# A three-factor contraction in two chunks: where the second chunk's first copies and products stand, and in which banks the natural products go

**Profiler page.** One profiled execution on the slowest core, in us unless ns is written; L12 is line 12 of the kernel. 1 busy time (PEld: TensorE's weight loads), 2 busy tenths in 40 slices (PEclk: granted clock), 3 DMA queues, 4 the chain that ended last, 5 costly groups with the idle time before them and its releaser, 6 DMA issues.

```text
span 173.0 us, 3234 instructions
## 1 busy us (share of the span) xinstructions
PE 156.3 (90%) x1372; PEld 122.2 (71%) x1372; DVE 64.5 (37%) x125; ACT 60.5 (35%) x109; POOL 36.5 (21%) x77
## 2 busy tenths in 40 slices
PE   6999999999999900199999999999999999999992
PEld 5643445999999900134388888899999998888881
DVE  0918300576666000649998000037776600000000
ACT  2166686666766200600000000057766752000001
POOL 8991000255444440000000000005550000000000
PEclk9999999999999995559999999999999999999999
DMA  5999999699996599496460000003011005919001
GB/s 173 383 275 313 253 271 326 196 376 291 293 353 210 193 304 346 191 205 148 99 280 0 0 0 4 0 0 97 30 41 27 0 4 106 212 45 331 36 0 61
DMA packets 17422, 28.00 MB, mean 162 GB/s; under 512 B 1984, under 2 KB 10432, under 8 KB 16960
## 3 DMA queue, kind: packets, MB, share of 16 engines
q1 hardware_dynamic: 15360, 25.69, 48.9%
q0 software_dynamic: 2048, 2.10, 4.5%
HBM read 17.30 MB, written 10.49 MB: 161 GB/s over the span
## 4 chain that ended last, share of the span: by engine, by line
PE 71%; SPq 17%; DMA 8%; ACT 1%; issue 1%; POOL 0%; POOLq 0%
PE acc_ps L655 16%; PE t_ps L620 9%; PE acc_ps L659 8%; SPq L215 8%; PE t_ps L598 5%; PE t_ps L630 5%; DMA x<-x_dims 4%; PE te_ps L644 4%; PE acc_ps L669 4%; PE acc_ps L558 3%; PE t_ps L582 3%; SPq L227 3%; PE t_ps L565 2%; SPq L232 2%; PE t_ps L603 2%; PE acc_ps L666 2%
## 5 line engine op out<-in xcount | busy, mean ns | idle before, releaser
L332 POOL DMA_DIRECT2D xb<-x_dims x64 | 32.0, 506 | 93.1 <-PE te_ps L644 92.9
L490 ACT ACTIVATE t<-t_ps 128x512 f32<-128x512 f32 x32 | 19.0, 597 | 46.7 <-PE t_ps L620 46.6
L399 DVE TENSOR_TENSOR z<-x 128x384 f32<-128x384 f32 x16 | 8.9, 559 | 66.1 <-PE t_ps L632 45.8
L620 PE MATMUL t_ps<-xb,z 128*128 128x128 f32 x256 | 32.6, 281 | 0.0
L620 PEld LDWEIGHTS t_ps<-xb,z 128*128 128x128 f32 x256 | 29.9, 191 | 3.1 <-issue 3.1
L655 PE MATMUL acc_ps<-t,v 128*128 128x256 f32 x128 | 28.2, 381 | 0.0
L655 PEld LDWEIGHTS acc_ps<-t,v 128*128 128x128 f32 x128 | 24.2, 190 | 4.2 <-issue 1.0
L412 DVE TENSOR_TENSOR z<-x 128x1024 f32<-128x1024 f32 x16 | 19.5, 1220 | 0.0
L598 PE MATMUL t_ps<-w_sb,w_pairs 128*128 128x512 f32 x12 | 8.2, 842 | 12.2 <-ACT t L497 12.2
L630 PE MATMUL t_ps<-xb,z 128*64 128x64 f32 x256 | 18.3, 225 | 0.0
L632 PE MATMUL t_ps<-xb,z 128*64 128x64 f32 x256 | 18.3, 225 | 0.0
(11 more groups left out here) (72 smaller groups left out, 132.6 us busy)
## 6 DMA issues: line engine op xcount, KB each, us to landing
d_te<-te SPq DMA_DIRECT2D x4, 768.0 KB, 8.1
w_sb<-w SPq DMA_DIRECT2D x8, 256.0 KB, 4.9
x<-x_dims SPq DMA_DIRECT2D x4, 512.0 KB, 8.4
xb<-x_dims POOLq DMA_DIRECT2D x64, 32.0 KB, 4.9
v<-d_row SPq DMA_DIRECT2D x1, 2048.0 KB, 8.7
gram<-d_te SPq DMA_DIRECT2D x2, 1024.0 KB, 5.9
d_row<-te SPq DMA_DIRECT2D x4, 256.0 KB, 3.3
d_flip<-te SPq DMA_DIRECT2D x4, 256.0 KB, 3.2
```

The source lines that it names most:

```text
L332: pool.dma_start(xb[r][rows, b, :, :].rearrange("p g f -> p (g f)"), x_dims[rows, cols])\
L490: act.activation(t1[:, :, at:at + QUAD_B], t1_ps[quad % 3][:, :].rearrange("p (b h) -> p h b", h=FIELDS), ACT.Copy).then_inc(t1_copied, 1)
L620: last = pe.matmul(t1_ps[quad % 3][:, i * P:(i + 1) * P], z1[r][:, g, :], xb[rb][:, :, g, :], start=True, stop=True)
```

**Timings so far.**

- median of 3 runs: 174.46 us (174.41 to 175.17)
- profiled execution, own time: 175.06 us
- profiled execution, span: 173.0 us
- mean granted TensorE clock: 0.961
- TensorE busy: 156.3 us (90%)
- VectorE busy: 64.5 us (37%)
- ScalarE busy: 60.5 us (35%)
- GpSimd busy: 36.5 us (21%)

**Task.**

```
inputs x: (512, 32, 32)   W0: (1024, 128)   W1: (4096, 128)
x1 = x
res = []
for W in (W0, W1):
    z  = einsum('bhd,bmd->bhmd', x, x1).reshape(b, 32 * prev, 32)
    x1 = einsum('bpd,pj->bjd', z, W)
    res.append(x1)
out = sum(concatenate(res, axis=1), axis=-1)      # (512, 256)
```

**Change tried.** On VectorE the products of oct 8 move behind the additions. On ScalarE the copies of x for octs 8 and 9 (the table LATER) move behind the evictions of oct 7. On TensorE natural_ps gets another order, the natural products no longer wait for all evictions at their start, and each of the first seven waits for the last eviction of its own bank (bank_emptied).

```diff
-        natural_ps = t1_ps + t2_ps + [acc_ps[1], te_ps]
+        natural_ps = [acc_ps[1], t1_ps[1], t2_ps[0], t1_ps[2], t1_ps[0], t2_ps[1], te_ps]
...
+        LATER = (CHUNK_OCTS, CHUNK_OCTS + 1)
...
             products(0)
             products(1)
-            for o in range(2, CHUNK_OCTS + 1):
+            for o in range(2, CHUNK_OCTS):
                 products(o)
             for n in range(NATURAL1 + NATURAL2):
                 add_natural(n)
...
             add_extra()
-            for o in range(CHUNK_OCTS + 1, OCTS):
+            for o in range(CHUNK_OCTS, OCTS):
                 products(o)
...
                 copy_te(o)
-                if o + 2 < OCTS:
+                if o + 2 < OCTS and o + 2 not in LATER:
                     copy_x(o + 2)
+                if o + 1 == CHUNK_OCTS:
+                    for later in LATER:
+                        copy_x(later)
...
             def natural_bank(n):
                 if n >= len(natural_ps):
                     pe.wait_ge(natural_added, n - len(natural_ps) + 1)
-                if natural_ps[n % len(natural_ps)] is te_ps:
+                else:
+                    bank_emptied(natural_ps[n])
+                return natural_ps[n % len(natural_ps)]
+
+            def bank_emptied(bank):
+                for k in range(3):
+                    if bank is t1_ps[k]:
+                        pe.wait_ge(t1_copied, max(q for q in range(2 * CHUNK_OCTS) if q % 3 == k) + 1)
+                for k in range(2):
+                    if bank is t2_ps[k]:
+                        pe.wait_ge(t2_copied, max(o for o in range(CHUNK_OCTS) if o % 2 == k) + 1)
+                if bank is te_ps:
                     pe.wait_ge(te_copied, CHUNK_OCTS)
-                return natural_ps[n % len(natural_ps)]
+                if bank is acc_ps[1]:
+                    staged_out(bank)
...
             def natural_products():
                 pe.wait_ge(w_pairs_made, 7)
-                pe.wait_ge(t1_copied, 2 * CHUNK_OCTS)
-                pe.wait_ge(t2_copied, CHUNK_OCTS)
                 for n in range(NATURAL1):
```

More of the change, by code:

```diff
@@ L43, with defer_kernel @@
 HJ = FIELDS * J
-def quads_kernel(nc, x_dims, w0_turned, w0_rows, w1, out):
+def defer_kernel(nc, x_dims, w0_turned, w0_rows, w1, out):
     with ExitStack() as ctx:
@@ L705 @@
     out = nc.dram_tensor("out", (2 * J, BATCH), F32, kind="ExternalOutput").ap()
-    quads_kernel(nc, *args, out)
+    defer_kernel(nc, *args, out)
     result = run_bass_kernel_spmd(nc, [arrays], core_ids=[0])
```

**Outcome.** The kernel now needs 8.4% less time.

The changed kernel takes 159.79 us (median of 4 runs, 159.42 to 159.95), the kernel before 174.44 us in the same comparison (4 runs): a ratio of 0.916, with a 95% interval of 0.911 to 0.922. The forecast was 159.5. The profiled execution took 159.42 us, with a span of 157.4.

What follows compares the result with a forecast made beforehand. TensorE was bound by a hole waiting for the load of x and slow products behind it; removing 12.25 us idle and 2.75 us half clock saves 15.0, from 174.46 to 159.5 us; 8 in 10 range 158.6 to 161.6.

Steps and rivals of the forecast that it cites:

- The hole: TensorE's idle time ahead of the first natural product, behind the load of x: start moves from 72.87 to 60.6, 12.25 us.
- The slow products: First five natural products, mostly at half clock after idleness, run at full clock: stage 10.55 us instead of 13.30, gaining 2.75.
- the sum by 0.86: Natural stage reckoned with one product every 0.86 us at full clock, 10.55 us in all.
- the sum: Output's start on TensorE comes 15.0 us earlier, at 71.15 instead of 86.17, from idle time and slow products removed.
- Bank order and waits: nothing: TensorE's natural products: new bank order gains some 0.1 us at most, the new waits cost 0 each.
- Additions: VectorE's additions stay covered: first one 1.3 us after the first product's start, 1.20 us per product, ending near 77.
- Products and copies of oct 8 and 9: VectorE and ScalarE work on x, moved later: ends near 83, TensorE asks at 97.3, so 14 us of cover.
- The stores of te: SP issues them near 64.3, right behind the x loads; te_slots and gram still arrive 5 to 13 us early.
- the two sums: Gram's arrival after te's stores: 81.2 if stores and x loads share nothing, 88.6 if stores wait for x; needed at 93.8.
- the rule that it names: Each DMA engine consumes a ring's descriptors in order, so te's stores stand behind the x loads; favours the later sum.
- The clock falls for want of a rest: Rival: TensorE, working some 150 us without pause, drops to half clock; second output alone gives 185.5 us; chance 0.02.
- Profiled execution and median: Whole kernel: profiled execution from 175.06 to 160.06 us; it lay 0.60 above the median, so the median forecast is 159.5.

Runs made afterwards that it cites:

- e7: Kernel before, with one edit: SP issues x parts 2 and 3 right behind the loads of v1 and flip1; 160.44 us, ratio 0.921.
- e1: The change without its half on TensorE: old bank order and the two old waits, copies and products moved; 159.73 us, ratio 0.917.
- e5: Kernel before, with 25 matmuls of zeros ahead of the natural products' wait; 173.99 us median of six runs.
- e2: Kernel before with only TensorE's half of the change (bank order and waits); 171.94 us, ratio 0.993.
- e3: The change without its edit on VectorE: oct 8's products ahead of the additions again; 170.90 us, ratio 0.985.
- e6: The change, with SP loading x parts 2 and 3 only behind te's stores and the loads of them; 159.50 us, ratio 0.921.
- e10: The change unaltered, run again beside a kernel with a shorter warm-up; 159.86 us, ratio 0.915.
- e0: The change unaltered, run again beside the change without its bank order; 160.11 us, ratio 0.919.
- e8: Kernel before, with 33 matmuls of zeros ahead of the natural products' wait, outlasting the load of x; 174.17 us, ratio 0.999.

**Why the prediction came out.**

- *The hole.* The first product was to start 0.93 us after the te stage's start; it was 0.97. e7 and e1 show the cause from both sides: with the load early, or with the copies behind the evictions, the wait is gone whatever the banks do.
- *The slow products.* Forecast 10.55 us for the stage, measured 10.65: the first product takes 0.1 us longer than the others, which the sum by 0.86 left out. e5 shows that the clock, not the work, made 2.7 us of the old 13.30. Together 14.88 us gained in TensorE's stretch where the sum had 15.0.
- *Bank order and waits: nothing.* e1 confirms it with the moves in place. Without them it is worth 2.89 us of TensorE's stretch (e2), which the prediction did not need.
- *Additions.* First addition 1.23 us after the first product (forecast 1.3), no product waited for one. The twelfth product needs the fifth addition and not, as the prediction says, the sixth (it takes the bank of the fifth product): the addition ended at 66.20, and TensorE came at 69.58. e3 shows what the move of the products is for: without it the stretch is 10.2 us longer.
- *Products and copies of oct 8 and 9.* Forecast to end near 83, they ended at 81.8; TensorE asked at 96.55. In e6 ScalarE's copies came 10.5 us later and VectorE's products ended 4.6 us later, and nothing showed.
- *The stores of te.* Here the size lay between the two sums, and the one that the prediction leaned to was too large. That one, stores that move nothing before x is in, gave gram 5 us of slack; it had 9.6. The stores took 14.45 us to the next issue, between the 10.5 of stores alone and some 19 of that sum (x's second load, issued at 62.3, landed 9.3 us later, at 71.6; plus 10.5 is 82.1). So whole transfers did not queue up one behind the other, as the prediction had read the rule that it names. What the Trainium skill, "DMA: Bandwidth & Descriptors", "Queues, rings and completion order", says of a ring's order on each engine can still hold, as no run here shows single engines. The time does not hang on it.
- *The clock falls for want of a rest.* It did not: the windows of the changed kernel show 148 us at the full clock (window of its span, with the columns of the earlier trace rows).

```profile
6.00:154.00 148.00, 148.00 (x1361) 116.86 (x1359) 62.66 (x120) 59.02 (x107) 30.86 (x63) 1.00 0.57 178
```

- *Profiled execution and median.* The forecast was 160.06 for the profiled execution and 159.5 for the median. It took 159.42: the gain was 14.88 and not 15.0, and 0.75 us more came from a quicker start than that of the execution before, which no term of the sum covers and which is chance. The median, 159.79, is 0.3 above the forecast.

**What to carry to other kernels.**

In an in-order queue, an instruction for the next stage that waits for a load is a wait for everything behind it; look at what stands directly behind the waiting instruction, and put there only work that is as late itself. Where two engines have such an instruction, undoing one shows little, so do not judge the halves of such a change one by one. Here the idle TensorE was paid for twice, by the hole of 12.16 us and by 2.7 us of half clock behind it, and loading earlier (where the queue that issues the load allows it) did the same as moving the work.

**What the runs showed of the hardware.**

The start of an execution was slow here even where the granted clock reads 1.00. In the profiled execution of before, the warm-up's rows took a median of 634 ns and at least 597, where such a row takes 379 in the output; its 12 rows lasted until the weight stage's start at 6.60. The changed kernel's lasted until 5.85, others' until 5.47 (e3) to 6.60 (e7, e10), with the same instructions. With the hole closed this goes straight into the time: the change's trace in e10 reached the last te stage 1.16 us later than its first one (60.08 against 58.92) and took 1.16 us longer (160.58 against 159.42). In e0 a wait of 0.9 us for a part of w1 came on top, in e3 one of 0.73.

The kernel before spreads more than the change: on the chip of e0 ten of its 11 runs took 172.95 to 175.00 us and one 176.32, the six of the change 159.57 to 160.64. That this comes from waiting for x is not shown: e8, which does not wait for it, took 173.32 to 175.30 us in 12 runs.

A load issued earlier into DMA engines that are busy already need not land earlier: x took 7.54 us in the trace of before and 8.84 in e2 (a DMA share of 0.97 over that time), where it was issued 0.85 us earlier against the te stage's start, and landed 0.45 later. These are single traces on two chips.
